# A two-layer graph and expert network: empty lanes skipped in the gathers, turned inner rows, six gather buffers

### What is the reference?

```python
x = x + gnn0(layernorm(x), src, dst)     # h @ W, then the sum over incoming edges / degree, batch norm, relu
x = x + ffn0(layernorm(x))               # H = gelu(h @ W1 + b1) (1024 wide); the best of 8 experts: prob * (H @ Wd[e] + bd[e])
x = x + gnn1(layernorm(x), src, dst, w)  # weighted sum over outgoing edges, normalised; two dense layers
x = x + ffn1(layernorm(x))               # best 2 of 8 experts: relu(h @ W1[e] + b1[e]) (512 wide) @ W2[e] + b2[e]
```

### What was edited?

- Both aggregations: lanes without an edge of the item's tile get an index beyond the table, and the gather has a bounds check that skips them. In the first layer this holds from item 128 on, in the second from item 12 on. VectorE makes the indices: four operations over 768 columns in the first, two in the second.
- Second experts: the inner product is made turned (hidden units on partitions, tokens in the free dimension), so it needs no transpose. The expert's weights are now the stationary operand; ScalarE first copies them, 128x1024, from their place chosen by a register into one of two fixed buffers. The bias is one value for each partition and block of 128, loaded early as 128x32 instead of a 2 MB broadcast at the end of the aggregation.
- First experts: six buffers for the gathered rows instead of four, now in the space of the x rows; four slots are gathered ahead instead of three.

```diff
-    NG = 4
-    hg = space(0, NG * (HID0 + D))...
+    NG = 6
+    hg = view(X[:, :, :].rearrange("p t d -> p (t d)"), 0, NG * (HID0 + D))...
...
+    def skip_others_second():
+        cols = slice(RING, ITEMS)
+        v.wait_ge(fields_out_s, 2)
+        vs.then(v.tensor_scalar(local_int.bitcast(F32)[:, cols], wt[:, cols], 0.0, beyond, ALU.is_equal, ALU.mult))
+        v.tensor_tensor(gidx[:, cols], gidx[:, cols], local_int.bitcast(F32)[:, cols], ALU.add).then_inc(fields_out_v, 1)
...
-            g.indirect_dma_start(ring[:, i % RING, 0:D], None, table,
-                                 IndirectOffsetOnAxis(ap=gidx[:, i:i + 1], axis=0)).then_inc(ring_in[i % RING], 16)
+            if not l and i == P:
+                g.wait_ge(fields_out_v, 5)
+            g.indirect_dma_start(ring[:, i % RING, 0:D], None, table, IndirectOffsetOnAxis(ap=gidx[:, i:i + 1], axis=0),
+                                 bounds_check=(l + 1) * T * P - 1, oob_is_err=False).then_inc(ring_in[i % RING], 16)
...
+    def skip_others_first(step):      # called at items 9, 10 and 11 of the first aggregation
+        cols = slice(P, IJ * P)
+        if step == 0:
+            vs.then(v.tensor_scalar(not_own, dloc[:, cols], -63.5, None, ALU.add))
+            vs.then(v.tensor_tensor(not_own, not_own, not_own, ALU.mult))
+        if step == 1:
+            vs.then(v.tensor_scalar(not_own, not_own, float(P * P) / 4, beyond, ALU.is_gt, ALU.mult))
+        if step == 2:
+            v.tensor_tensor(gidx[:, cols], gidx[:, cols], not_own, ALU.add).then_inc(fields_out_v, 1)
...
-        for i in range(3):
+        for i in range(NG - 2):
             gather_hidden(i)
         for i in range(SLOTS0 + 1):
-            gather_hidden(i + 3)
+            gather_hidden(i + NG - 2)
...
+        y.dma_start(b1c.rearrange("p (e c) -> p e c", c=KH1), f1_b1.rearrange("e (c p) -> p e c", p=P),
+                    allow_slow_non_contiguous=True).then_inc(ew_in, 16)
...
-        y.dma_start(b1e, f1_b1.rearrange("e h -> (e h)").partition_broadcast(P)).then_inc(ew_in, 16)
...
-                    v.wait_ge(h_tr, 2 * T + i - 1)
-                v.tensor_tensor(h1[:, i % 2, :], bank[2 + i % 2][:, :],
-                                b1e[:, ds(regs[i // 4][i % 4] // KD, HID1)], ALU.add).then_inc(biased, 1)
+                    v.wait_ge(ht_s, T + i - 1)
+                v.tensor_tensor(h1[:, i % 2, :].rearrange("p (c n) -> p c n", n=P),
+                                bank[2 + i % 2][:, :].rearrange("p (c n) -> p c n", n=P),
+                                b1c[:, ds(regs[i // 4][i % 4] // (KD * P), KH1)].unsqueeze(2).broadcast_to([P, KH1, P]),
+                                ALU.add).then_inc(biased, 1)
...
+            s.activation(w1s[:, i % 2, :], w1e[:, ds(regs[i // 4][i % 4], KD * HID1)], ACT.Copy).then_inc(e_ht_s, 1)
...
-                s.activation(h1t[:, u % 2, :], bank[4][:, :], ACT.Relu).then_inc(ht_s, 1)
+                s.activation(h1t[:, u % 2, :], h1[:, u % 2, :], ACT.Relu).then_inc(ht_s, 1)
...
-            if u >= 0:
-                m.wait_ge(biased, 2 * T + u + 1)
-                if u >= 1:
-                    m.wait_ge(ht_s, T + u)
-                transpose_rows(h1[:, u % 2, :], bank[4]).then_inc(h_tr, 1)
...
-                for k in range(KD):
-                    last = m.matmul(bank[2 + i % 2][:, :], lhsT=xt3[:, i % 3, k * P:(k + 1) * P],
-                                    rhs=w1e[:, ds(regs[i // 4][i % 4] + k * HID1, HID1)], start=k == 0, stop=k == KD - 1)
+                for c in range(KH1):
+                    for k in range(KD):
+                        last = m.matmul(bank[2 + i % 2][:, c * P:(c + 1) * P],
+                                        lhsT=w1s[:, i % 2, k * HID1 + c * P:k * HID1 + (c + 1) * P],
+                                        rhs=xt3[:, i % 3, k * P:(k + 1) * P], start=k == 0, stop=k == KD - 1)
```

More of the change, by code:

```diff
@@ L205, in build @@
     late_rows = space(31232, 3 * LO * 2).rearrange("p (b w) -> p b w", b=3)
+    not_own = space(34816, (IJ - 1) * P)
     total, first, first_row, rows, row0, gap, gap_rise, base = [space(45056 + 196 * n, T, parts=NGRP) for n in range(8)]
@@ L284, in build @@
     token_t = space(33792, 2 * P, parts=T).rearrange("p (n c) -> p n c", c=2)
-    NG = 4
-    hg = space(0, NG * (HID0 + D)).rearrange("p (n h) -> p n h", h=HID0 + D)
+    NG = 6
+    hg = view(X[:, :, :].rearrange("p t d -> p (t d)"), 0, NG * (HID0 + D)).rearrange("p (n h) -> p n h", h=HID0 + D)
     ht0 = space(20480, 2 * HID0).rearrange("p (n h) -> p n h", h=HID0)
@@ L315, in build @@
     w2e = view(C, 4 * E1 * KD * HID1, E1 * KH1 * D)
-    b1e = view(R, 0, E1 * HID1)
+    b1c = space(31232, E1 * KH1)
+    w1s = space(21552, 2 * KD * HID1).rearrange("p (n h) -> p n h", h=KD * HID1)
     b2e = view(rec_space, 0, E1 * D)
@@ L697, in take_records_tensor @@
         else:
-            m.wait_ge(fields_out_v, 6)
+            m.wait_ge(fields_out_v, 7)
         for j in range(IJ):
@@ L714, in take_records_vector @@
             v.tensor_copy(gidx[:, cols], bank[6 + j // 4][:, 0:cols.stop - cols.start]).then_inc(fields_out_v, 1)
-        v.wait_ge(fields_out_v, 6)
+        v.wait_ge(fields_out_v, 7)
         vs.then(v.tensor_scalar(local_int, gidx[:, :], P - 1, None, ALU.bitwise_and))
@@ L718, in take_records_vector @@
         v.tensor_copy(dloc[:, :], local_int).then_inc(fields_out_v, 1)
-        v.wait_ge(fields_out_v, 8)
+        v.wait_ge(fields_out_v, 9)
+    def skip_others_second():
[3 more added lines that the diff above has]
+        v.tensor_tensor(gidx[:, cols], gidx[:, cols], local_int.bitcast(F32)[:, cols], ALU.add).then_inc(fields_out_v, 1)
     def one_hots(b):
@@ L780, in aggregate_gpsimd @@
     def aggregate_gpsimd(l, table, beside):
-        g.wait_ge(fields_out_v, (2, 7)[l])
+        g.wait_ge(fields_out_v, (2, 10)[l])
         g.wait_ge(turned, (2, 4)[l])
@@ L1034, in merge_rows @@
         s.activation(merged_rows[:, n % 2, :], group_bank(n)[:, 0:2 * LO], ACT.Copy).then_inc(rows_merged, 1)
+    def skip_others_first(step):
[7 more added lines that the diff above has]
+            v.tensor_tensor(gidx[:, cols], gidx[:, cols], not_own, ALU.add).then_inc(fields_out_v, 1)
     def beside_first_vector(i):
+        if 9 <= i < 12:
+            skip_others_first(i - 9)
         if i % HOTS == 4 and (i // HOTS + 1) * HOTS < EC:
@@ L1753, in moe0_vector @@
                 take_records_vector()
+            if i == WEIGHTS_AT + 2:
+                skip_others_second()
         v.wait_ge(e_mm, SLOTS0)
@@ L2162, in second_choices_tensor, with hold_weights @@
             route_turn(2)
+    def hold_weights(i, regs):
+        if i < SLOTS1:
+            if i == SLOTS0:
+                s.wait_ge(routed, 6)
+            if i % 4 == 0:
+                regs[i // 4] = reg_values(ENG.Activation, texp[0:1, i:i + min(4, SLOTS1 - i)], 7 * KD * HID1)
+            if i >= 2:
+                s.wait_ge(h_made, 2 * T + i - 1)
+            s.activation(w1s[:, i % 2, :], w1e[:, ds(regs[i // 4][i % 4], KD * HID1)], ACT.Copy).then_inc(e_ht_s, 1)
     def ffn1_scalar():
+        regs = {}
+        s.wait_ge(ew_in, EW)
+        s.wait_ge(routed, 4)
+        hold_weights(0, regs)
         for i in range(SLOTS1 + 2):
@@ L2172, in ffn1_scalar @@
             if u >= 0:
-                s.wait_ge(h_tr, 2 * T + u + 1)
+                s.wait_ge(biased, 2 * T + u + 1)
                 if u >= 2:
                     s.wait_ge(e_mm, SLOTS0 + u - 1)
-                s.activation(h1t[:, u % 2, :], bank[4][:, :], ACT.Relu).then_inc(ht_s, 1)
+                s.activation(h1t[:, u % 2, :], h1[:, u % 2, :], ACT.Relu).then_inc(ht_s, 1)
+            hold_weights(i + 1, regs)
     def ffn1_tensor():
@@ L2191, in ffn1_tensor @@
             u = i - 1
-            if u >= 0:
-                m.wait_ge(biased, 2 * T + u + 1)
-                if u >= 1:
-                    m.wait_ge(ht_s, T + u)
-                transpose_rows(h1[:, u % 2, :], bank[4]).then_inc(h_tr, 1)
             if i < SLOTS1:
                 m.wait_ge(xt_in, T + i + 1)
+                m.wait_ge(e_ht_s, SLOTS0 + 1 + i + 1)
                 if i >= 2:
                     m.wait_ge(biased, 2 * T + i - 1)
-                for k in range(KD):
-                    last = m.matmul(bank[2 + i % 2][:, :], lhsT=xt3[:, i % 3, k * P:(k + 1) * P],
-                                    rhs=w1e[:, ds(regs[i // 4][i % 4] + k * HID1, HID1)], start=k == 0, stop=k == KD - 1)
+                for c in range(KH1):
[3 more added lines that the diff above has]
+                                        rhs=xt3[:, i % 3, k * P:(k + 1) * P], start=k == 0, stop=k == KD - 1)
                 last.then_inc(h_made, 1)
```

### What does the profiler show before the change?

One profiled execution on the slowest core, in us unless ns is written; L12 is line 12 of the kernel. 1 busy time (PEld: TensorE's weight loads), 2 busy tenths in 40 slices (PEclk: granted clock), 3 DMA queues, 4 the chain that ended last, 5 costly groups with the idle time before them and its releaser, 6 DMA issues.

```text
span 3549.7 us, 47924 instructions
## 1 busy us (share of the span) xinstructions
PE 2879.4 (81%) x12583; PEld 2010.3 (57%) x12583; DVE 2411.3 (68%) x6173; ACT 1212.2 (34%) x3194; POOL 2235.8 (63%) x2178
## 2 busy tenths in 40 slices
PE   5777776888888879997999777777777777699999
PEld 4443444666666656665888344444454444476776
DVE  5687788898888886655666566667666666543333
ACT  4444556677777654342111011111111111122222
POOL 1677667777777754400566777777777776256665
PEclk9899889999999989998999678888888887899999
DMA  5333323333333335532555444444444446233333
GB/s 165 101 101 102 92 82 95 102 101 101 102 99 102 101 91 163 154 140 86 174 190 177 131 135 138 135 135 138 140 135 134 138 135 108 80 56 60 60 61 52
DMA packets 205854, 407.66 MB, mean 115 GB/s; under 512 B 44165, under 2 KB 127710, under 8 KB 205200
## 3 DMA queue, kind: packets, MB, share of 16 engines
q0 software_dynamic: 124624, 303.07, 33.0%
q1 hardware_dynamic: 74768, 95.12, 7.9%
q10 hardware_dynamic: 6192, 6.29, 0.6%
HBM read 319.06 MB, written 88.96 MB: 115 GB/s over the span
## 4 chain that ended last, share of the span: by engine, by line
PE 52%; DVE 22%; issue 11%; DMA 6%; ACT 3%; POOL 2%; DVEq 2%; POOLq 0%; ACTq 0%
PE bank L776 15%; DVE acc_or_weights L743 7%; PE bank L2202 5%; PE bank L2210 5%; PE bank L1301 5%; PE bank L1530 5%; DMA ring_or_weights<-scaled_and_whole_rows,item_other_node 4%; PE bank L1974 3%; PE bank L1812 3%; DVE normed L981 2%; PE bank L1100 2%; PE bank L1545 2%; DMA normed<-hidden_rows,normed 2%; POOL ring_or_weights L790 2%; PE bank L1025 1%
## 5 line engine op out<-in xcount | busy, mean ns | idle before, releaser
L790 POOL DMA_INDIRECT ring_or_weights<-gather_table,item_other_node x830 | 862.1, 1039 | 297.7 <-issue 166.1
L743 DVE TENSOR_TENSOR acc_or_weights<-bank,acc_or_weights 128x257 f32 (+1 forms) x1660 | 703.1, 424 | 477.1 <-PE bank L776 387.4
L790 POOL DMA_INDIRECT ring_or_weights<-scaled_and_whole_rows,item_other_node x830 | 788.5, 950 | 255.6 <-issue 172.8
L776 PE MATMUL bank<-ring_or_weights 128*128 128x256 f32 x1660 | 618.3, 484 | 271.4 <-DVE acc_or_weights L743 142.4
L776 PEld LDWEIGHTS bank<-ring_or_weights 128*128 128x128 f32 x1660 | 320.1, 227 | 525.0 <-issue 376.5
L776 PE MATMUL bank<-ring_or_weights,normed 128*128 128x257 f32 x1660 | 514.2, 410 | 118.6 <-DVE acc_or_weights L743 51.3
L776 PEld LDWEIGHTS bank<-ring_or_weights,normed 128*128 128x128 f32 x1660 | 293.1, 199 | 239.9 <-issue 193.9
L1100 PE MATMUL bank<-acc_or_weights,normed 128*98 128x256 f32 x782 | 265.2, 422 | 143.9 <-ACT acc_or_weights L1088 139.9
L1301 PE MATMUL bank<-identity,normed 128*128 128x128 f32 x1806 | 267.8, 281 | 68.7 <-DVE normed L605 46.1
L735 DVE TENSOR_SCALAR ring_or_weights<-iota_row,item_local_node,item_weight 128x128 f32<-128x128 f32 x830 | 299.7, 361 | 5.4 <-issue 5.4
L1301 PEld LDWEIGHTS bank<-identity,normed 128*128 128x128 f32 x1806 | 223.9, 147 | 133.1 <-issue 75.7
(11 more groups left out here) (354 smaller groups left out, 4282.3 us busy)
## 6 DMA issues: line engine op xcount, KB each, us to landing
hidden_rows<-normed SPq DMA_DIRECT2D x49, 512.0 KB, 2.7
ring_or_weights<-gather_table,item_other_node POOLq DMA_INDIRECT x830
ring_or_weights<-scaled_and_whole_rows,item_other_node POOLq DMA_INDIRECT x830
acc_or_weights<-in_L_ffn_Wd SPq DMA_DIRECT2D x8, 1024.0 KB
acc_or_weights<-in_L_ffn_W SPq DMA_DIRECT2D x16, 512.0 KB, 6.6
gather_table<-normed SPq DMA_DIRECT2D x7, 896.0 KB, 4.1
hidden_rows<-x_rows SPq DMA_DIRECT2D x7, 896.0 KB
gather_table<-normed SPq DMA_DIRECT2D x24, 258.0 KB, 3.4
```

Of the source, the lines that this page charges most:

```text
L743: v.tensor_tensor(into, bank[i % nbank][:, 0:width], into, ALU.add).then_inc(added, 1)
L776: m.matmul(bank[i % nbank][:, 0:width], lhsT=hot, rhs=ring[:, i % RING, 0:width], start=True, stop=True).then_inc(sum_made, 1)
L790: g.indirect_dma_start(ring[:, i % RING, 0:D], None, table, IndirectOffsetOnAxis(ap=gidx[:, i:i + 1], axis=0)).then_inc(ring_in[i % RING], 16)
```

### How fast was the old version?

| | before |
|---|---|
| median of 3 runs | 3550.36 us (3548.83 to 3556.52) |
| profiled execution | 3551.65 us, span 3549.7 us |
| first aggregation and the sort | about 280 to 1290 us of the span |
| first experts | about 1680 to 1950 us |
| second aggregation with the dense layers | about 1960 to 3020 us |
| second experts | about 3060 to 3550 us |
| busy TensorE / VectorE / ScalarE / GpSimd | 81% / 68% / 34% / 63% |
| mean granted TensorE clock, 700 to 1300 us | 0.99 |
| the same, 2150 to 2600 us | 0.84 |
| the same, 3300 to 3550 us | 0.99 |
| chain that ended last | PE 52%, DVE 22%, issue 11%, DMA 6% |

### What happened to the run time?

New time over old: 1.0038, so close to no change.

The changed kernel took 3568.67 us (median of 9 runs, 3563.53 to 3571.37), the kernel before 3553.95 us beside it. The ratio is 1.0038, 95% interval 1.0028 to 1.0048: slower by 0.4%, some 14 us. The forecast was 3520 us, a gain.

The account below looks back on a forecast made before the run. TensorE, VectorE and GpSimd were taken to run nearly level in the edge aggregations, and TensorE to bound both expert stages. The sum was 3550 - 20 - 15 + 5 = 3520 us, range 3488 to 3544.

Parts of the forecast that it names:

- -20 for the first experts: First experts: gathers starting about two slots earlier remove nearly all of TensorE's wait for gathered hidden rows, about -20 us.
- -15 for the second: Second experts: four of six transposes leave, sixteen narrow pieces replace four wide; -0.13 us in 112 slots, -15 us.
- +5 for the aggregations: Both aggregations: longer gathers mostly absorbed, six extra VectorE operations, small strided bias load, a few late gathers shorter; +5 us.
- the 40 to 50 ns: Aggregations: possible added cost of the bounds check per gather, from rows taking 1005 ns with a check against 965 ns without.
- 82.8 us of waits for TensorE: Second layer: GpSimd's waits for others, 82.8 us of 1044 us or 0.10 us an item, absorb most of the check.
- a way to a slower kernel, 3565 us: Aggregations: check with skipped lanes costs 0.15 us a gather, exceeding slack, adding some 50 us; chance of slower 0.07.
- The forecast's own sum by busy time: Second experts, per slot: transposes save 0.57 us, inner matmuls go from 1.90 to 2.10 us; net -0.37 us at best.
- a worry that the transposes were hidden under other work: Second experts: groups' busy times exceed the slot, so with transposes mostly hidden about -0.05 us a slot; -0.13 us taken.
- The narrow record: Second experts: a narrow f32 matmul piece goes at its weight load's pace, 0.131 us, so sixteen take 2.10 us.
- two idle times for the gathered rows: First experts: TensorE waits 15.2 us before matmuls and 24.0 us before weight loads, overlapping in part; nearly all should go.

### Why was the prediction wrong?

The forecast was 3520 us, from -20 for the first experts, -15 for the second and +5 for the aggregations; the kernel went from 3554.0 to 3568.7 us.

**Main cause.** The bounds check makes every indirect gather 0.052 us longer (median 946 to 998 ns), and the aggregations are paced by those gathers: duration plus a fixed gap of 0.30 us, 1.25 us before and 1.30 us after, 830 times in each of two layers. In the profiles both stages got 44 us longer. The changed kernel with the check but with all lanes gathered took 3574.2 us, and the same without the check 3496.0 us: the check alone costs 78 us, more than the rest of the change gains. TensorE's granted clock was lower with the check as well (0.79 against 0.85 from 2200 to 2600 us), but there the gathers followed one another at their own duration plus the gap, so it had no part in that stage's pace.

**The step that failed.** The forecast saw the 40 to 50 ns coming (it took them from a scatter with a bounds check, 1005 ns, beside a gather without, 965 ns) and then let them vanish: it read GpSimd's idle time of 255.6 us, less 172.8 us named "issue", as 82.8 us of waits for TensorE, 0.10 us an item, that would absorb them. There was no such slack. In the timeline each gap is 0.30 us, with "issue" or with TensorE as its releaser, and after the change the idle time was 255.7 us. So +44 us stood in the second layer in place of nearly nothing, and +44 us in the first; the forecast had +5 us for both with all that goes with them. The forecast also named a way to a slower kernel, 3565 us, close to what was measured. That is luck: it asked for a check of 0.15 us a gather against a slack of 0.10 us, and measured were 0.052 us and no slack in the second layer.

The Trainium skill, in "Perfetto Trace Analysis", section "DMA Instruction — SWDGE (GPSIMD)", says that the profiler's end of such an instruction is when the last DSP (a processor of GpSimd) has generated its descriptors, not when the data has moved. The trace agrees: a gather took 1003 ns in the mean both with skipped lanes and with all 128 moved.

**First layer.** Here GpSimd did have some real waits: before the change 44 gaps were over 0.35 us, with 31 us beyond 0.30 us in sum, and after it 12 gaps with 14 us. So 17 us of 43 us were absorbed. In the changed kernel that was lost again, as gathers that took longer than the median added more (busy time less 830 medians: 93 us, 77 before); with the check but no skipped lane it was 86 us and the stage lengthened by 36 us only. These are single profiled executions, and why some gathers take longer is open.

**What skipping lanes brings.** Nearly nothing for the 6% fewer lanes as such (the second aggregation's gathers took 1084.1 us with skipping and 1084.2 us with the check alone), but 12 us at one place that the forecast missed. In the last items of the second aggregation all lanes are empty and read row 0 (in the changed kernel, which skips them, the gathers' queue moved 0.00 MB there in 12 us, before 0.94 MB). Before the change the DMA engines were 92.5% busy moving 78 GB/s, and the chain of work that ended last waited 11.5 us for the last gathers. With the lanes skipped this wait was 2.2 us, and the stretch to the first inner matmul 50.4 us, where it was 62.1 us with the check alone. Giving each empty lane a row of its own, with plain gathers, shortened it as well, from 63.5 to 53.2 us, at no cost to the gathers (median 946 ns): 3490.2 us in all, the fastest kernel here. For the same bytes the DMA engines were then 28.5% busy. The whole of skipping, by the ratios to the kernel before (1.0038 with, 1.0070 without), is 11 us.

**Second experts.** Right in direction, sized too small: -15 us forecast, -40 us in that stretch, and with the turned rows alone the kernel took 3501.2 us, 49 us less than the kernel before it ran beside. The forecast's own sum by busy time gave -0.37 us a slot, and a slot did go from 4.10 to 3.73 us, but that the two agree is luck: it had -0.57 us for the four transposes and +0.20 us for the narrow records, and from start to start they were -0.43 us and +0.06 us. The forecast cut this sum to a third out of a worry that the transposes were hidden under other work. Part of the worry was right, as records on TensorE overlap (six transposes are busy 0.82 us and take 0.65 us). But TensorE stood still for only 7.1 us ahead of the transposes in 450 us, and not at all ahead of the inner matmuls, so the time from start to start of what it no longer does was gained in full. The narrow record was taken as 0.131 us, from another stage's weight loads; here sixteen take 1.78 us, 0.111 us each.

The Trainium skill, in "TensorE: Matmul & The Clock Gate", section "LDWEIGHTS (loading the stationary operand)", gives columns / 1.2 as the nanoseconds of a weight load. For 128 columns that is an estimate of 107 ns, near the 0.111 us that this trace has from one narrow record to the next.

**First experts.** -20 us forecast. The stage lost 13 us in the profiles, and six buffers alone gave 3543.6 us, a ratio of 0.9979, some 7 us. The mechanism was right and the size too large: the forecast took 20 us out of two idle times for the gathered rows that overlap (15.2 us ahead of matmuls, 24.0 us ahead of weight loads) and let nearly all of it go, and after the change 6.7 and 7.2 us of them are left.

**Do the parts add up?** By ratios to the kernel before: turned rows -48 us, six buffers -7 us, together -55 us; plain gathers with both and with the index operations took -54 us. So these parts add up. The check adds 78 us to that and skipping takes 11 us off: +13 us, measured +14 us. This second sum is no test of its own, as both prices are differences between these same kernels.

### What carries over to other kernels?

Before an idle time is called slack, look at its pieces in the timeline: a gap of constant length before each instruction, whatever releaser is named, is part of that instruction's period, and a few per cent on the instruction are then paid every time. Count the issues, not the bytes: skipping 6% of the lanes saves no issue, and the price is due on all of them. Where the point is only that padding lanes fetch something harmless, point them at different rows and leave the check out.

### What did the runs show of the hardware?

- A bounds check on an indirect gather of 128 rows added 0.052 us to it (946 to 998 ns), and the record has a 29 ns register move beside each; the number of lanes skipped made no difference to the duration.
- Between two indirect gathers GpSimd's record has a gap of 0.30 us, and a memset of the same engine (median 0.12 us, up to 0.23 us) fits into it at no cost to the pace (1.25 us).
- Gathers in which all 128 lanes read the same row kept the DMA engines 92.5% busy in 12 us for 0.94 MB; with a row for each lane the same queue had them 28.5% busy for 0.99 MB.
- Sixteen narrow f32 matmul records (128 columns) took 1.78 us from start to start, four wide ones (512 columns) of the same product 1.72 us.
